# Where twelve experts' weights are loaded: before or behind a scatter of tokens, with three smaller reorderings

## The chip, the cores and the metric

The kernel runs on one core of a Trainium2 chip. The time is the device time of one execution in microseconds (us). The kernel before took 1134.19 us, the median of three runs (1133.14 to 1138.12). The engines are named as in the profile: PE is TensorE (PEld its weight load), DVE is VectorE, ACT is ScalarE, POOL is GpSimd, SP is SyncE. SPq and POOLq are the sequencers that issue transfers.

## The reference

A block of three parts over 1024 tokens (2 batches of 512) of width 512, all in float32:

```python
x = x + 0.5 * ffn(layernorm(x))      # "FFN 0"
x = x + attention(layernorm(x))      # 32 query heads, 8 key/value heads of 128, causal
x = x + 0.5 * ffn(layernorm(x))      # "FFN 1", the same weights

def ffn(h):                          # h: 1024 x 512
    shared = (silu(h @ Wg.T) * (h @ Wu.T)) @ Wd.T            # inner width 512
    p = softmax(h @ gate.T)                                  # 16 experts
    top = the 2 largest p of each token, scaled to sum to 1
    routed = sum over the 2 chosen experts e of top_e * ((silu(h @ G_e.T) * (h @ U_e.T)) @ D_e.T)   # inner width 128
    return routed + shared
```

## The kernel before, in words

All float32 products are made of three faster ones: each operand is cut into a high half (written by ACT with a copy to another type) and a low half (the difference, written by DVE or POOL), and PE multiplies high by high, low by high and high by low. So each weight block and each activation block has a high and a low tile (`_hi`, `_lo`).

**An FFN** (`feed_forward(n)` of each engine, n = 0 or 1) goes as follows. Layernorm in two halves of four token tiles (`normalise`, `turned_norm`), the first product of the shared experts (`first_gate_up`), then the router. PE computes the logits of both batches into two banks (`router`, L1443 and L1446), ACT copies each bank (`logT[0]` is named `wide`, `logT[1]` is named `sg` in the rows, L690), and PE turns them with small products (L1454) into one bank. DVE then finds the two best experts of each token (`router`, ending in `chosen`, L1059), PE counts with small products how many tokens stand ahead of each (`rank`, L1531 and L1535; its place is inside the shared product `gate_up(n, 1)`, ahead of the fifteenth next product, at `c == 1` of the second half), and DVE turns the counts into places in a table sorted by expert (`place`, ending in `rows`, L1081). POOL scatters the normalised rows with 16 indirect DMAs from `xn` to `x_rows` in device memory (L582). All the while PE works on the shared experts.

**The routed part** (`routed`) goes over 31 tiles of 128 sorted rows, each with one expert. In step j of PE's program the rows of tile j+1 are turned (`turn`, L1546; it waits for the load of that tile), tile j is multiplied by gate and up weights (L1585) and tile j-1 by the down weights (L1596). The expert of a tile is read at run time from a packed word (`places`). ACT cuts the tile's weights (`back`, L756, and `front`, L750); `back` waits until the weights are there, by a count on the semaphore `moe[n].weights`, which every landed expert raises by 16. In FFN 0 the steps with j < EARLY_TILES (7) wait only for the half of the experts that holds the tile's own, `there[k + 2]`; later steps wait for all sixteen. For the inputs used here the tiles 0 to 6 belong to experts 0 to 3, the tiles 7 to 9 to experts 4 and 5 and all later ones to experts from 6 up (worked out from the reference's router: 24 tiles hold tokens, 7 are padding).

**The order of transfers** is the order of SP's program; they share one hardware queue. In FFN 0 SP loads x and the first shared weights, clears `x_rows` from a zeroed piece of SBUF (7936 KB, L430; semaphore `once.cleared`), loads experts 0 to 7 (768 KB each, L435) with the third shared block between, waits for these eight, loads expert 8, waits for the scatter (`route[n].scattered`), loads the row tiles 0 to 3 (256 KB each, L404), then experts 9 to 15 with the row tiles 4 and 5 between them, and then stores result tiles (L409) and loads row tiles in turn. In FFN 1 all sixteen experts are loaded ahead of the wait for the scatter, in two batches of eight.

**The end of an FFN:** POOL gathers the two result rows of each token with 16 indirect DMAs (L593), DVE adds them to x (`combine(n, t)`: token tiles t and t+1, two parts each, L1209) and adds the shared down products (`add_down`, L1127). After FFN 1 the eight token tiles of x are stored in order (L506), each as soon as it is added.

Of the kernel before, what the change touches and what calls it, by code (L numbers as in the profile page):

```python
# [31 lines left out]
EARLY_TILES = 7  # L32
LOADED_HALF = NEXP // 2 * 16
# [3 lines left out]
EARLY = (1, 8)  # L37
RING = 4
# [29 lines left out]
def build(nc, x_in, ffn_w, gate_w, wq, wkv, wd, out):  # L68
    keep = ExitStack()
    with keep:  # L70
# [197 lines left out]
        def places(eng, it, loads=False):  # L268
# [6 lines left out]
            return at, [((word >> 4 * k + 3 & 1) + 1) * LOADED_HALF for k in range(RING + 2)]  # L275
# [107 lines left out]
        def _(sp):  # L383
# [27 lines left out]
            def feed_forward(n):  # L411
# [25 lines left out]
                for e in range(NEXP // 2):  # L437

                    if n == 0 and e == 4:
                        load_shared(n, 2)  # L440
                    load_expert(e)
                if n == 1:
                    load_shared(n, 2)

                sp.wait_ge(moe[n].weights, LOADED_HALF)
                if n == 0:

                    sp.wait_ge(once.cleared, 16)
                for e in range(NEXP // 2, NEXP // 2 + EARLY[n]):
                    load_expert(e)  # L450

                sp.wait_ge(route[n].scattered, 2 * TT * 16)
                for k in range(4):
                    load_tile(n, 0, k)


                left = range(NEXP // 2 + EARLY[n], NEXP)
                for e in left[:1]:
                    load_expert(e)
                load_tile(n, 1, 0)  # L460
                for e in left[1:3]:
                    load_expert(e)
                load_tile(n, 1, 1)
                for e in left[3:]:
                    load_expert(e)
                for k in range(4):
                    store_tile(n, 0, k)
                    if k < 2:
                        load_tile(n, 1, k + 2)
                with sp.Fori(2, TILES // 4) as it:  # L470
# [40 lines left out]
        def _(pool):  # L511
# [60 lines left out]
            def feed_forward(n):  # L572
                if n == 1:
                    low_gu(n, 0)
# [91 lines left out]
        def _(act):  # L666
# [20 lines left out]
            def router(n):  # L687
                for b in range(BATCH):
                    act.wait_ge(route[n].logits, b + 1)
                    nc.scalar.activation(logT[b], bank[1 + 2 * b][0:2 * NEXP, :],  # L690
                                         ACT.Copy).then_inc(route[n].out, 1)
# [47 lines left out]
            def routed(n):  # L739
# [19 lines left out]
                def step(it, k):  # L759
                    nonlocal at, there  # L760
                    j, par = 4 * it + k, k % 2
                    if j <= TILES - 2:
                        back(1 - par, at[k + 2], there[k + 2] if n == 0 and j < EARLY_TILES else 2 * LOADED_HALF)
# [18 lines left out]
                back(0, at[1], there[1] if n == 0 else 2 * LOADED_HALF)  # L782
# [138 lines left out]
            def feed_forward(n):  # L921
# [17 lines left out]
                shared(n, 0, 1)  # L939
                router(n)  # L940
# [911 lines left out]
```

## Time and profile before

| | us |
|---|---|
| median of the three runs | 1134.19 |
| the profiled execution, its own time | 1138.87 |
| its span from first to last instruction | 1136.8 |
| PE busy | 1094.1 (96% of the span) |
| DVE busy | 797.6 (70%) |
| ACT busy | 640.2 (56%) |
| POOL busy | 543.3 (48%) |

FFN 0 fills the span from its start to about 200 us, attention from there to about 950 us, FFN 1 the rest. The mean granted clock of TensorE is 0.991 of its full 2.4 GHz; the places where it is lower lie in the two FFNs. The share of the DMA engines is near its maximum over the first 90 us and again from about 956 to 1001 us, and small in attention. The profiled execution took 2.07 us more than its span and 4.68 us more than the median, so sums are made in its own time and then moved by 4.68 us.

### The profile page before, as it was taken

How to read it: one execution, taken by the hardware profiler on the slowest of the kernel's cores; microseconds unless marked ns; L12 is line 12 of the kernel's file. 1: busy time of each engine (PE TensorE's matmuls, PEld its weight loads, DVE VectorE, ACT ScalarE, POOL GpSimd, SP SyncE). 2: the span in 40 equal slices, each digit the busy share in tenths (PEclk: the TensorE clock that was granted, in tenths of full speed). 3: DMA queues.
4: the chain of work that ended last, by engine and by line, in shares of the span. 5: the costliest groups of instructions: out<-in, count | busy, mean ns of one | idle time of the engine just before them, and what ended most of it. 6: DMA issues, size and time to landing. Idle time of an engine off the chain costs nothing.

```text
span 1136.8 us, 22421 instructions
## 1 busy us (share of the span) xinstructions
PE 1094.1 (96%) x6584; PEld 944.0 (83%) x6584; DVE 797.6 (70%) x2139; ACT 640.2 (56%) x1737; POOL 543.3 (48%) x540
## 2 busy tenths in 40 slices
PE   8989999899999999999999999999999998989996
PEld 6867777688988998999898898899899996778875
DVE  6766867866667667667666676766766777668866
ACT  4356753466647556556656564755665655357750
POOL 1455648166436426426525543643642540456644
PEclk9899999999999999999999999999999999999998
DMA  9985656100200200110010020020010005955546
GB/s 354 417 332 184 184 189 222 56 1 1 94 1 2 93 0 0 37 55 0 37 55 0 0 92 0 0 92 0 0 37 1 1 2 201 382 195 178 186 159 203
DMA packets 38622, 114.85 MB, mean 101 GB/s; under 512 B 4384, under 2 KB 4384, under 8 KB 36512
## 3 DMA queue, kind: packets, MB, share of 16 engines
q1 hardware_dynamic: 33440, 97.30, 23.7%
q0 software_dynamic: 5120, 16.78, 4.3%
q8 instruction: 32, 0.52, 0.2%
q14 instruction: 30, 0.25, 0.1%
HBM read 79.20 MB, written 34.87 MB: 100 GB/s over the span
## 4 chain that ended last, share of the span: by engine, by line
PE 80%; DVE 6%; DMA 4%; ACT 3%; POOL 3%; issue 3%; POOLq 0%; DVEq 0%; SPq 0%; ACTq 0%
PE bank L1610 22%; PE bank L1649 13%; PE bank L1741 9%; PE bank L1682 8%; PE bank L1585 7%; PE bank L1623 6%; PE bank L1596 4%; PE bank L1499 3%; PE bank L1546 2%; DMA xn<-x_rows 2%; POOL yg L593 2%; POOL x_rows L582 1%; PE bank L1518 1%; PE bank L1737 1%; PE bank L1678 1%
## 5 line engine op out<-in xcount | busy, mean ns | idle before, releaser
L611 POOL TENSOR_TENSOR scores<-scores,pinv 128x512 f32<-128x512 f32 (+3 forms) x256 | 180.3, 738 | 205.3 <-DVE pinv L1317 205.3
L1216 DVE TENSOR_TENSOR pT_lo<-bank,pT_hi 128x512 fp32r<-128x512 f32 (+2 forms) x192 | 100.9, 553 | 92.7 <-ACT pT_hi L849 92.5
L554 POOL TENSOR_TENSOR tback_lo<-experts,tback_hi 128x768 fp32r<-128x768 f32 x62 | 114.2, 1843 | 69.5 <-ACT tback_hi L756 69.5
L878 ACT ACTIVATE scores<-scores,nmax 128x512 f32<-128x512 f32 (+3 forms) x256 | 140.5, 560 | 0.0
L1281 DVE CUSTOM_DVE_ANT_0 scores<-bank,causal 128x512 f32<-128x512 f32 (+3 forms) x256 | 112.1, 485 | 1.4 <-issue 0.4
L849 ACT ACTIVATE pT_hi<-bank 128x512 fp32r<-128x512 f32 (+2 forms) x192 | 87.0, 489 | 41.5 <-PE bank L1623 41.4
L1610 PE MATMUL bank<-xnT_hi,wqs_hi 128*128 128x512 f32 x256 | 102.7, 401 | 0.6 <-DVE vv_lo L1220 0.6
L1610 PE MATMUL bank<-xnT_lo,wqs_hi 128*128 128x512 f32 x256 | 101.3, 396 | 0.0
L1610 PE MATMUL bank<-xnT_hi,wqs_lo 128*128 128x512 f32 x256 | 101.2, 395 | 0.0
L1623 PE MATMUL bank<-ident,scores 128*128 128x128 f32 x640 | 90.9, 273 | 2.8 <-DVE pT_lo L1216 2.5
L1623 PEld LDWEIGHTS bank<-ident,scores 128*128 128x128 f32 x640 | 75.5, 141 | 11.8 <-DVE pT_lo L1216 2.7
L1231 DVE TENSOR_TENSOR x<-bank,x 128x512 f32<-128x512 f32 x112 | 76.2, 681 | 0.1
L1682 PE MATMUL bank<-kT_hi,qT_hi 128*128 128x512 f32 (+2 forms) x192 | 73.4, 382 | 1.6 <-DVE qT_lo L1220 1.6
L623 POOL TENSOR_TENSOR right_b_lo<-raw_d,right_b_hi 128x512 fp32r<-128x512 f32 x24 | 31.2, 1298 | 83.8 <-ACT right_b_hi L817 83.8
L825 ACT ACTIVATE left_a_hi<-bank 128x256 fp32r<-128x256 f32 x96 | 33.2, 381 | 63.1 <-PE bank L1737 63.1
L1741 PE MATMUL bank<-pT_hi,vv_hi 128*128 128x512 f32 (+2 forms) x192 | 66.0, 344 | 1.5 <-DVE pT_lo L1216 0.8
L1596 PE MATMUL bank<-experts,hT 128*128 x124 | 64.5, 601 | 1.5 <-ACT hT L768 1.5
L1682 PE MATMUL bank<-kT_hi,qT_lo 128*128 128x512 f32 (+2 forms) x192 | 65.1, 339 | 0.0
L1741 PE MATMUL bank<-pT_hi,vv_lo 128*128 128x512 f32 (+2 forms) x192 | 64.9, 338 | 0.0
L825 ACT ACTIVATE left_s_hi<-first_o 128x256 fp32r<-128x256 f32 x96 | 36.6, 412 | 50.3 <-DVE first_o L1245 50.3
L1741 PE MATMUL bank<-pT_lo,vv_hi 128*128 128x512 f32 (+2 forms) x192 | 64.9, 338 | 0.0
L582 POOL DMA_INDIRECT x_rows<-xn,rows x32 | 32.0, 1001 | 68.6 <-DVE rows L1081 59.5
(242 smaller groups left out, 3528.2 us busy)
## 6 DMA issues: line engine op xcount, KB each, us to landing
experts<-in_ffn_w SPq DMA_DIRECT2D x32, 768.0 KB, 11.9
xn<-x_rows SPq DMA_DIRECT2D x62, 256.0 KB, 2.8
y_rows<-xn SPq DMA_DIRECT2D x62, 256.0 KB, 2.0
raw_q<-in_wq SPq DMA_DIRECT2D x8, 1024.0 KB, 5.5
raw_d<-in_wd SPq DMA_DIRECT2D x8, 1024.0 KB, 4.8
x_rows<-experts SPq DMA_DIRECT2D x1, 7936.0 KB, 29.9
raw_w<-in_ffn_w SPq DMA_DIRECT2D x8, 768.0 KB, 6.0
raw_kv<-in_wkv SPq DMA_DIRECT2D x8, 512.0 KB, 3.4
```

The costliest lines, as they stand in the source:

```text
L554: nc.gpsimd.tensor_tensor(tback[par][1][:], experts[:, bass.ds(at + FRONT, GU - FRONT)], tback[par][0][:].bitcast(F32), ALU.subtract).then ...
L611: nc.gpsimd.tensor_tensor(s, s, pinv[k % 2][:, i:i + 1].to_broadcast([P, P * (i + 1)]), ALU.mult).then_inc(att.normed, 1)
L849: nc.scalar.activation(pT[0][:, lo_col:hi_col], bank[b][:, 0:hi_col - lo_col], ACT.Copy).then_inc(att.t_hi, 1)
L878: nc.scalar.activation(s, s, ACT.Exp, bias=nmax[par][:, i:i + 1], scale=-1.0, accum_out=psumr[par][:, i:i + 1]).then_inc(att.exp, 1)
L1216: nc.vector.tensor_tensor(pT[1][:, lo_col:hi_col], bank[b][:, 0:hi_col - lo_col], pT[0][:, lo_col:hi_col].bitcast(F32), ALU.subtract).then ...
L1281: nc.vector.tensor_tensor_reduce(sp_[par][:, TRI[i]:TRI[i + 1]], bank[bk][:, c:c + w], causal[:, 512 - w:512], -SCORE_SCALE, 3.0e38, ALU.a ...
L1596: last = nc.tensor.matmul(bank[6 + 1 - par][:], hT[:], experts[:, bass.ds(at[k] + GU, HID)], start=True, stop=True)
L1610: last = nc.tensor.matmul(into[:], w[a][:, c, :], xnT[z][:, c, b * SEQ:(b + 1) * SEQ], start=(m == 0), stop=(m == 3 * HC - 1))
L1623: last = nc.tensor.transpose(bank[b][:, at + (i - j) * P:at + (i - j + 1) * P], sp_[par][:, TRI[i] + j * P:TRI[i] + (j + 1) * P], ident[:])
L1649: last = nc.tensor.matmul(o_bank[:, half * 2 * P:(half + 1) * 2 * P], left(i, head_pair, b)[a][:, half * P:(half + 1) * P], right[WEIGHT[i ...
L1682: last = nc.tensor.matmul(bank[bk][:, c:c + P * (i + 1)], qT[a][:, i * P:(i + 1) * P], kT[b][z][:, 0:P * (i + 1)], start=(m == 0), stop=(m ...
L1741: last = nc.tensor.matmul(bank[1][:, j * P:SEQ], vv[bu][a][:, j, :], pT[z][:, COL[j]:COL[j] + SEQ - j * P], start=(j == 0 and m == 0), sto ...
```

## The change

The expert weights are now counted in quarters of four. In FFN 0 only experts 0 to 3 are loaded ahead of the scatter. The other twelve follow the first row tiles: expert 4, row tile 4, experts 5 and 6, row tile 5, expert 7, store of result tile 0, row tile 6, then (after waits for the clearing and for experts 4 to 7) experts 8 and 9, store 1, row tile 7, experts 10 and 11, store 2, a wait for experts 8 to 11, experts 12 and 13, store 3, experts 14 and 15. In FFN 1 all sixteen are still loaded ahead of the scatter, now in quarters, each with a wait for the ones before it. EARLY_TILES is 9, and an early step waits for the quarter of its tile's expert.

In FFN 0 the low half of the first shared weights is made by POOL (it was by POOL already in FFN 1). ACT copies the first batch's logits ahead of the first silu, the second batch's behind it. DVE makes the first low activations behind the choice of experts. `rank` stands at `c == 2`, three products later in PE's program. At the end `combine(n, 0)` is split around `multiply`, and the last `add_down` of FFN 1 is split: two of its four tiles ahead of `combine(1, 6)`.

```diff
-EARLY_TILES = 7
-LOADED_HALF = NEXP // 2 * 16
+EARLY_TILES = 9
+QUARTER = NEXP // 4
+LOADED_QUARTER = QUARTER * 16
+LOADED_ALL = NEXP * 16
...
-            return at, [((word >> 4 * k + 3 & 1) + 1) * LOADED_HALF for k in range(RING + 2)]
+            quarter = LOADED_QUARTER * (QUARTER - 1)
+            early = [(word >> 4 * (k - 1) if k else word << 4) & quarter for k in range(RING + 2)]
+            return at, [e + LOADED_QUARTER for e in early]
...
-                for e in range(NEXP // 2):
-                    if n == 0 and e == 4:
-                        load_shared(n, 2)
-                    load_expert(e)
+                def quarters_there(count):
+                    sp.wait_ge(moe[n].weights, count * LOADED_QUARTER)
+                def load_quarter(q):
+                    for e in range(QUARTER * q, QUARTER * q + QUARTER):
+                        load_expert(e)
+                load_quarter(0)
                 if n == 1:
-                    load_shared(n, 2)
-                sp.wait_ge(moe[n].weights, LOADED_HALF)
-                if n == 0:
-                    sp.wait_ge(once.cleared, 16)
-                for e in range(NEXP // 2, NEXP // 2 + EARLY[n]):
-                    load_expert(e)
+                    quarters_there(1)
+                    load_quarter(1)
+                load_shared(n, 2)
+                if n == 1:
+                    for q in (2, 3):
+                        quarters_there(q)
+                        load_quarter(q)
                 sp.wait_ge(route[n].scattered, 2 * TT * 16)
                 for k in range(4):
                     load_tile(n, 0, k)
-                left = range(NEXP // 2 + EARLY[n], NEXP)
-                for e in left[:1]:
-                    load_expert(e)
+                later = iter(range(QUARTER, NEXP) if n == 0 else ())
+                def load_later(count):
+                    for e in itertools.islice(later, count):
+                        load_expert(e)
+                if n == 0:
+                    quarters_there(1)
+                load_later(1)
                 load_tile(n, 1, 0)
-                for e in left[1:3]:
-                    load_expert(e)
+                load_later(2)
                 load_tile(n, 1, 1)
-                for e in left[3:]:
-                    load_expert(e)
+                load_later(1)
                 for k in range(4):
                     store_tile(n, 0, k)
                     if k < 2:
                         load_tile(n, 1, k + 2)
+                    if k % 2 == 0 and n == 0:
+                        if k == 0:
+                            sp.wait_ge(once.cleared, 16)
+                        quarters_there(2 + k // 2)
+                    load_later(2)
...  (POOL)
             def feed_forward(n):
-                if n == 1:
-                    low_gu(n, 0)
+                low_gu(n, 0)
...  (ACT)
-                shared(n, 0, 1)
-                router(n)
+                router(n, 0)
+                gate(n, 0)
+                router(n, 1)
+                high(n, 0)
...  (DVE)
-                    low_gu(n, 0)
...
-                shared(n, 0, 1)
+                multiply(n, 0)
                 then = router(n)          # now ends with low(n, 0)
...
-                combine(n, 0)
+                combine(n, 0, (0,))
                 multiply(n, SLOTS - 2)
+                combine(n, 0, (1,))
...
             combine(1, 4)
+            add_down(1, SLOTS - 1, range(0, HALF // 2))
             combine(1, 6)
-            add_down(1, SLOTS - 1)
+            add_down(1, SLOTS - 1, range(HALF // 2, HALF))
...  (PE)
-                        if half == 1 and s == 1 and c == 1:
+                        if half == 1 and s == 1 and c == 2:
                             rank(n)
```

The order of SP's transfers in FFN 0 from the third shared block on, before (`experts` are the weights, `xn<-x_rows` is a load of a row tile, `y_rows<-xn` a store of a result tile):

```order
L397 DMA raw_w<-in_ffn_w 128x1536
L435 DMA experts<-in_ffn_w 128x1536 x5
L404 DMA xn<-x_rows 128x512 x4
L435 DMA experts<-in_ffn_w 128x1536
L404 DMA xn<-x_rows 128x512
L435 DMA experts<-in_ffn_w 128x1536 x2
L404 DMA xn<-x_rows 128x512
L435 DMA experts<-in_ffn_w 128x1536 x4
L409 DMA y_rows<-xn 128x512
L404 DMA xn<-x_rows 128x512
```

And the same stretch of the changed kernel, up to the last weights:

```order
L401 DMA raw_w<-in_ffn_w 128x1536
L408 DMA xn<-x_rows 128x512 x4
L439 DMA experts<-in_ffn_w 128x1536
L408 DMA xn<-x_rows 128x512
L439 DMA experts<-in_ffn_w 128x1536 x2
L408 DMA xn<-x_rows 128x512
L439 DMA experts<-in_ffn_w 128x1536
L413 DMA y_rows<-xn 128x512
L408 DMA xn<-x_rows 128x512
L439 DMA experts<-in_ffn_w 128x1536 x2
L413 DMA y_rows<-xn 128x512
L408 DMA xn<-x_rows 128x512
```

Five loads of experts have left the place ahead of the first row tiles, and behind row tile 7 (the last row shown) there are still experts 10 to 15; row tile 8 follows them.

On ACT, around the first silu of an FFN (`sg<-bank 128x512`), before:

```order
L683 ACTIVATE xnT_hi<-bank 128x4x128 x4
L720 ACT_TABLE_LOAD
L720 ACTIVATE sg<-bank 128x512
L726 ACTIVATE ab_hi<-sg 128x512
L690 ACTIVATE wide<-bank 32x512
L690 ACTIVATE sg<-bank 32x512
```

And in the changed kernel:

```order
L697 ACTIVATE xnT_hi<-bank 128x4x128 x4
L703 ACTIVATE wide<-bank 32x512
L733 ACT_TABLE_LOAD
L733 ACTIVATE sg<-bank 128x512
L703 ACTIVATE sg<-bank 32x512
L739 ACTIVATE ab_hi<-sg 128x512
```

The copies of the logits (`wide` and `sg` with 32x512) stood behind the high half of the first activations (`ab_hi`); now one stands ahead of the table load and one ahead of `ab_hi`.

## Rows read from the trace of the kernel before

**Rows 1.** The page's first line, and the whole execution's span.

```profile
span 1136.8 us, 22421 instructions
```

**Rows 2.** The chain that ended last, 28 to 100 us: start, us, what.

```profile
28.45 6.45 PE bank L1499 x15
...
58.86 5.41 DMA x_rows<-xn,rows
64.28 2.71 DMA xn<-x_rows
...
77.17 10.49 DMA xn<-x_rows
...
95.22 0.44 PE bank L1546 x4
...
98.06 0.44 PE bank L1546 x4
```

**Rows 3.** Timeline of SP's queue behind the scatter of FFN 0.

```profile
66.08 0.43 SPq L435 DMA_DIRECT2D experts<-in_ffn_w  x1
...
70.08 2.44 SPq L435 DMA_DIRECT2D experts<-in_ffn_w  x4
```

**Rows 4.** Issues by window (KB, us to landing): 70.05 to 70.5, 71.7 to 72.5.

```profile
experts<-in_ffn_w SPq DMA_DIRECT2D x1, 768.0 KB, 9.9
...
experts<-in_ffn_w SPq DMA_DIRECT2D x2, 768.0 KB, 13.5
```

**Rows 5.** Windows: us, engines' busy time, then PEclk, DMA share, GB/s.

```profile
65.00:66.00 1.00, 0.00 (x0) 0.00 (x0) 0.00 (x0) 0.00 (x0) 0.00 (x0) 1.00 0.68 117
...
76.00:80.00 4.00, 4.00 (x32) 3.47 (x31) 3.27 (x6) 3.35 (x9) 2.17 (x2) 1.00 1.05 430
...
84.00:87.70 3.70, 0.55 (x2) 0.00 (x0) 1.40 (x3) 0.84 (x1) 2.12 (x2) 1.00 1.03 396
87.70:92.40 4.70, 4.70 (x22) 3.56 (x23) 1.64 (x4) 2.19 (x5) 0.33 (x1) 0.65 0.32 119
```

**Rows 6.** Timeline of FFN 0's start: first low weights, table load, the logits' turn.

```profile
13.62 1.22 DVE L1106 TENSOR_TENSOR wgu_lo<-raw_w,wgu_hi 128x1024 fp32r<-128x1024 f32 x1
...
22.37 1.28 ACT L720 ACT_TABLE_LOAD   x1
...
26.18 1.06 PE L1454 MATMUL bank<-fold,wide 32*128 32x16 f32 x8 [0.67 <-ACT wide L690]
```

**Rows 7.** POOL's low half in FFN 1; a DVE instruction beside POOL's work in FFN 0.

```profile
952.11 2.41 POOL L538 TENSOR_TENSOR wgu_lo<-raw_w,wgu_hi 128x1024 fp32r<-128x1024 f32 x1 [17.67 <-ACT wgu_hi L704]
...
72.02 1.22 DVE L1168 TENSOR_TENSOR tfront_lo<-experts,tfront_hi 128x256 fp32r<-128x256 f32 x1
```

**Rows 8.** The chain in FFN 1, behind the turned logits.

```profile
969.86 5.21 PE bank L1499 x15
...
1004.61 1.03 issue
```

**Rows 9.** Timeline of SP's queue and POOL in FFN 1.

```profile
973.64 4.29 SPq L435 DMA_DIRECT2D experts<-in_ffn_w  x8
...
1003.00 5.44 SPq L404 DMA_DIRECT2D xn<-x_rows  x6
...
998.47 0.97 POOL L582 DMA_INDIRECT x_rows<-xn,rows  x1 [0.30 <-issue]
```

**Rows 10.** Issues by window, us to landing: 977 to 978 (weights), 997.1 to 997.4 (scatter).

```profile
experts<-in_ffn_w SPq DMA_DIRECT2D x2, 768.0 KB, 18.5
...
x_rows<-xn,rows POOLq DMA_INDIRECT x1, 4.0
```

**Rows 11.** Timeline of the two FFNs' ends.

```profile
179.84 2.08 DVE L1209 SCALAR_TENSOR_TENSOR x<-yg,wtop,x 128x512 f32<-128x512 f32 x3 [0.56 <-DMA yg<-y_rows,rows]
...
184.05 0.47 PE L1518 MATMUL bank<-wdn_late_hi,ab_hi 128*128 128x512 f32 x1 [1.26 <-DVE ab_lo L1139]
...
1131.66 2.48 DVE L1127 SCALAR_TENSOR_TENSOR x<-bank,x 128x512 f32<-128x512 f32 x4
```

More of the change, by code:

```diff
@@ L1 @@
+import itertools
 from contextlib import ExitStack
@@ L36 @@
 DOWN_AT = {s: DOWN_ORDER.index(s) for s in DOWN_ORDER}
-EARLY = (1, 8)
 RING = 4
@@ L685, in turned_norm, with router @@
                                          ACT.Copy).then_inc(norm[n].hi, 1)
[L687 to L691, printed above, removed]
+            def router(n, b):
+                act.wait_ge(route[n].logits, b + 1)
+                nc.scalar.activation(logT[b], bank[1 + 2 * b][0:2 * NEXP, :],
+                                     ACT.Copy).then_inc(route[n].out, 1)
             def weigh(n):
@@ L762, in step @@
                     if j <= TILES - 2:
-                        back(1 - par, at[k + 2], there[k + 2] if n == 0 and j < EARLY_TILES else 2 * LOADED_HALF)
+                        back(1 - par, at[k + 2], there[k + 2] if n == 0 and j < EARLY_TILES else LOADED_ALL)
                     if j <= TILES - 2:
@@ L781, in routed @@
                 at, there = places(act, 0, loads=True)
-                back(0, at[1], there[1] if n == 0 else 2 * LOADED_HALF)
+                back(0, at[1], there[1] if n == 0 else LOADED_ALL)
                 act.wait_ge(ffn[n].dn_lo, BEFORE // 2)
@@ L1060, in router @@
                 nc.vector.tensor_tensor(below_top[:], top8[:, :, 1], top8[:, :, 0], ALU.subtract).then_inc(s.sub, 1)
+                low(n, 0)
                 return then
@@ L1114, in low_dn, with add_down @@
                                         ALU.subtract).then_inc(ffn[n].dn_lo, 1)
-            def add_down(n, s):
+            def add_down(n, s, tiles=range(HALF)):
                 f = ffn[n]
-                for t in range(HALF):
+                for t in tiles:
                     tile = HALF * (s % 2) + t
@@ L1197, in routed, with combine @@
                 tile_steps(step)
-            def combine(n, t):
-                for m in range(2):
+            def combine(n, t, parts=(0, 1)):
+                for m in parts:
                     for tile in (t, t + 1):
```

## The prediction

> **What bounds the kernel now.** I read the span first [rows 1], then the chain of waits. In attention the chain is a stream of matrix products with no transfer in it, and nothing there is edited, so only the two FFNs count. In FFN 0 the reader is to see four things in the chain [rows 2]: fifteen products of 0.43 us (6.45 us) ahead of `rank`, the last scatter (issued 58.86, landed 5.41 later, at 64.27), the first row tile behind it (2.71), and then a row tile, number 6, that takes 10.49 us: issued 77.17, there at 87.66. The timeline of SP's queue and the times to landing say why: seven experts were issued between 66.08 and 72.5 [rows 3], the last of them landed 13.5 us after its issue, at 85.7 [rows 4], and tile 6 stood behind it in one queue. In the windows [rows 5] the DMA engines are full meanwhile (430 GB/s), PE works 0.55 us of 3.7, and then its clock is down (mean 0.65 over 4.7 us). From 95.22 on a tile costs 2.84 us (98.06 - 95.22) [rows 2], and PE is the bound again.
>
> Below, T0 is the moment the scatter has landed and SP goes on: 64.28 before.
>
> **Part 1, T0 comes earlier.** Three edits work on it.
> - DVE no longer makes `wgu_lo` (1.22 us, some 1.1 of it in its stream) [rows 6]; POOL makes it in 2.41 [rows 7] while it has nothing else. Had POOL begun only where DVE did, it would be done 1.2 later; but it can start as soon as ACT has cut the high half, while DVE still normalises. If that cover were gone, 1.2 us of PE's first products would be the price. The second half of the layernorm and PE's logits move up by 1.1.
> - The turn of the logits began at 26.18 behind ACT's copies [rows 6] and the shared product at 28.45 [rows 2]. ACT was free at 22.37, where it loaded the table [rows 6]. Now it is free at 21.3, waits some 1.1 for the first batch's logits, then copy (0.6), table load (1.28), silu (0.6) and second copy (0.6): 25.5. Half of the turn (2.27 / 2 = 1.1) follows: 26.6. Gain 1.85 for PE, the 1.1 included.
> - `rank` stands behind 18 products instead of 15. In FFN 0 fifteen took 6.45 us, all at half clock; in FFN 1 they took 5.21, half clock for only part of it [rows 2, 8]. Eighteen take 7.7 at half clock throughout, 4.2 at 0.235 each at full clock, and 5.21 + 0.7 = 5.9 as in FFN 1. So `rank` starts at 34.3, 30.8 or 32.5 instead of 34.9. I take 32.5, as PE's turn of the logits then waits for nothing longer than FFN 1's does: gain 2.4, ends 0.6 and 4.1.
> - The moved low half may slow DVE, whose normalising instructions now run beside POOL. In the trace a DVE instruction of 128x256 takes 1.22 us beside POOL's `tback_lo` [rows 7], as long as four times the elements take alone [rows 6]; it reads two tiles of SBUF, the normalising one reads one. Bounds 0 to 1.9 us; I take 0. The Trainium skill (GPSIMD Engine Reference, its table of the engine) says that VectorE contends with GpSimd for SBUF in instructions with two SBUF inputs or in a 2-port mode; were the normalising instruction in that mode, the whole 1.9 would be paid and the sum below would rise by it.
> - The last scatter landed 5.41 us after its issue while an expert was in flight [rows 2]; a scatter in FFN 1 with no weights in flight took 4.0 [rows 10]. Gain 1.4, ends 0 and 2. The issues themselves are POOL's own time and don't change.
>
> T0 falls to 64.28 - 2.4 - 1.4 = 60.5. PE, shifted by 2.4 as well, is done with its shared work before the first tile arrives (64.4 - 2.4 against 60.5 + 2.7), so the whole 3.8 counts there.
>
> **Part 2, the weights behind T0.** Five more experts, 3.9 MB, stand behind T0: twelve instead of seven. The three ahead of row tile 5 and the one behind it land as their counterparts did: the one issued at 70.08 took 9.9, T0 + 15.7 [rows 3, 4]. Three more experts took until 85.7, so one costs (85.7 - 80.0) / 3 = 1.9 us of the full queue, and a row tile or a result tile, a third of it, 0.63. Tile 6 is now early (its own issue was at T0 + 12.9). But row tile 8 is issued behind expert 15. Ahead of it, after T0 + 14.9 (0.8 us of landing taken off), stand eight experts (15.2 us), tiles 6 and 7 and results 0 to 3 (3.8) and itself (0.6): 34.5, and 0.8 to land, T0 + 35.4. The two waits for a quarter each empty the queue. From issue to the first bytes an empty queue needs about 1.4 us (tiles issued at 64.28, the window from 65 to 66 a third full [rows 2, 5]), and the wait sees a landing 0.8 us after its bytes; stores and tiles fill part, so I count 2.9 for both, ends 0 and 5. Tile 8 is there at T0 + 38.3 = 98.8.
>
> PE wants it in step 7. Before, PE had run dry in step 5 at 84.5 [rows 5], T0 + 20.2; two tiles on, step 7 could turn at T0 + 25.9, so PE idles over 12 us. Before, the turn of step 7 stood at 95.2 [rows 2], its own stall and slow clock included. Late by 3.6. No weights are late for ACT by then: tiles 7 to 9 need experts 4 and 5 (T0 + 15.7), tile 10 needs all sixteen a step and a half after tile 8.
>
> The clock: an idle stretch of 3.2 us was followed by a mean clock of 0.65 over 4.7 us [rows 5], so by 3.3 us at 1.2 instead of 2.4 GHz, a loss of 1.6; the early stretch of FFN 0 stayed down for all fifteen products, 6.5 us, worth 3.2 [rows 2]. After 12 us of idling I take 2.4. It comes on top, since the 95.2 holds the old one already.
>
> The Trainium skill (DMA: Bandwidth & Descriptors, Specifications) puts a core's HBM limit at about 358 GB/s. The trace does not agree: it shows 430 and 396 GB/s in this stage [rows 5]. By the page the 9.4 MB of twelve experts would take 26.4 us instead of 22.8 and tile 8 would be 3.6 us later still, an estimate from that page.
>
> **Part 3, the ends.** At FFN 0's end DVE multiplied behind four additions of 0.69, three of them in one run, and PE waited 1.26 us for what followed [rows 11]; two of the four now stand between the product and its low half, whose high half takes ACT 0.7 meanwhile. PE gains 0.7, but DVE's stream after it waits for the next gathers; I take 0.5, ends 0 and 0.8. At FFN 1's end four shared additions (2.48) follow the last gathered ones [rows 11]; two now fill a wait for the gather: 1.2 off the end, ends 1.0 and 1.3. In FFN 1's own middle nothing waits for the split.
>
> **Part 4, FFN 1's weights.** Here all sixteen stay ahead of the scatter, but two more waits empty the queue. Before, eight were issued from 973.64 [rows 9] and the last landed 18.5 after its issue, at 996.4 [rows 10], with the last scatter issued at 998.47 and SP free at 1003.00, 4.5 later [rows 9]. With the queue emptied once more the last weights land near 998 to 1000, beside the last scatters, whose landing then is nearer to FFN 0's 5.4. PE's slack there is 1.0 us, idle already [rows 8]. The logits' copy gains 0.5, the three products cost 0.7, nothing in sum. I take +0.8, ends -0.6 and +2.5.
>
> **Sum.** +3.6 + 2.4 - 0.5 - 1.2 + 0.8 = +5.1 us. In the profiled execution's time 1138.87 + 5.1 = 1144.0; the median stood 4.68 lower, so 1139.3.
>
> **Rivals.**
> - The early chain pays for the weights. If the clock stays up (`rank` 4.1 earlier) and the waits cost nothing, T0 is 58.8 and tile 8 is there at 94.2: -1.0, clock +1.7, ends -1.7, FFN 1 nothing: -1.0, so 1133.2. For it: stores and tiles lie between the quarters. Against it: the small products of the turn, behind which the clock fell in both FFNs, remain [rows 2, 8].
> - On the other side, faster. A row tile is not held by the weights ahead of it but by the load on the engines, and lands in about 2.7 us as the first did [rows 2] once fewer weights are queued at a time (never more than four). Then step 7 comes at T0 + 25.9 = 86.4, 8.8 earlier than 95.2, and with the ends and FFN 1 -9.7: 1124.5. It decides from the point where tile 8 lands less than about 6 us after its issue. Against it: tile 6 landed 2 us after the last expert, in the order of issue.
> - Heavier collisions. The clock stays low for both measures (+0.8), the waits cost 5 (+2.1), T0 gains only 2.7 (+1.1), FFN 1 pays 2.5 (+1.7): +10.8, 1145.0. A quarter's wait also stops SP's stores, so DVE's result copies could stall behind it.
> - The change doesn't bring T0 forward at all, because `rank` moved back and the clock is down throughout: 1143.1.
>
> **How the numbers follow.** The forecast has 0.50, with 1136.5 to 1142.5 as its own range; the first rival 0.20, the second 0.07, the third 0.18, the fourth 0.05. A measurement of this kernel can tell about 0.5% from no change, that is 5.7 us: faster is below 1128.5, slower above 1139.9. Faster is the second rival, 0.07. Same is the first rival and a little over half of the forecast's, 0.20 + 0.27 = 0.47. Slower is the rest, 0.23 + 0.18 + 0.05 = 0.46. The range reaches into both neighbours: 1132.5 to 1146.0.
>
> **What would show it.** In the changed kernel's trace: the first row tiles issued near 60.5; `rank` near 32.5; the scatters landing in 4 us; row tile 8 with some 9 us to landing and PE waiting for it 10 us or more around 90 to 99, followed by a low clock; two dips of GB/s between T0 + 16 and T0 + 29; in FFN 1 SP's first row tile between 1003 and 1005 plus the shift; one wait of DVE for the gather filled at the end. The forecast is wrong if PE's wait for row tiles behind T0 is below 6 us in sum, or if T0 has not moved.

## The result and the profile after

The changed kernel takes 1150.62 us, the median of 8 runs (1148.17 to 1153.83). The kernel before took 1134.27 us, the median of 8 (1133.14 to 1138.12), and 1135.1 to 1135.2 in the three later groups of runs. The ratio is 1.0142, with a 95% interval of 1.0124 to 1.0161: slower by 16.3 us. The prediction was 1139.3 us, with a range of 1132.5 to 1146.0. It is wrong: too low by 11.3 us and outside its range. The profiled execution of the changed kernel took 1148.42 us (span 1146.6, mean clock 0.986), 2.2 us below its own median. That of before took 1138.87, 4.6 above its median.

The chain of waits of the changed kernel in FFN 0 (start in us, duration, what):

```profile
25.98 5.94 PE bank L1516 x18
31.97 0.86 PE bank L1552 x8
57.19 2.72 DMA x_rows<-xn,rows
59.92 2.65 DMA xn<-x_rows
...
78.22 9.15 DMA experts<-in_ffn_w
...
90.46 9.25 DMA xn<-x_rows
...
99.75 1.12 PE bank L1563 x4
...
101.72 1.92 PE bank L1602 x9
103.64 1.71 PE bank L1613 x2
105.34 0.46 PE bank L1563 x4
...
106.28 1.07 PE bank L1602 x9
...
108.21 0.44 PE bank L1563 x4
```

Beside [rows 2] the reader sees the early chain work: the products start at 25.98 instead of 28.45, `rank` (L1552) at 31.97 instead of 34.90, and the last scatter lands 2.72 us after its issue instead of 5.41. So T0 is 59.92 instead of 64.28. Then comes the new stall. The last load of the third quarter, issued at 78.22, lands 9.15 us later; SP's timeline has its own wait for it from 79.29 to 87.40, 8.1 us. Row tile 8, issued at 90.46, lands 9.25 us later. Step 7 turns at 99.75; before it was 95.22. The turn of step 8 follows at 105.34, 5.59 us behind that of step 7, where a step at full clock takes 2.84 [rows 2]. PE has no pause in it and waits for no transfer: its products run at half clock, as the windows below show, and that costs 2.75 us. The next turn is at 108.21, 2.87 later.

What PE waited for between 60 and 110 us in the changed kernel (us in total, times, longest):

```profile
PE bank L1563 <- DMA xn<-x_rows: 15.4, 3, 13.3
```

And its windows (us, then each engine's busy time, the granted clock, DMA share, GB/s):

```profile
90.00:92.00 2.00, 0.00 (x0) 0.00 (x0) 0.00 (x0) 0.00 (x0) 0.00 (x0) 0.90 0.96 329
92.00:100.00 8.00, 0.25 (x1) 0.26 (x2) 0.00 (x0) 0.00 (x0) 0.00 (x0) 0.50 1.01 391
100.00:104.00 4.00, 4.00 (x18) 3.77 (x18) 1.13 (x3) 1.46 (x4) 0.00 (x0) 0.50 0.33 127
...
1008.00:1016.00 8.00, 0.47 (x3) 0.04 (x1) 1.43 (x1) 1.15 (x2) 1.72 (x1) 0.83 0.50 195
1016.00:1020.00 4.00, 3.86 (x12) 3.20 (x13) 2.46 (x5) 0.77 (x2) 0.07 (x1) 0.50 0.60 215
```

PE stands 13.3 us at one stretch, the DMA engines are full (1.01), and behind it PE works 4 us of 4 at half clock. The last two rows show the same of PE in FFN 1 (idle, then at half clock), where [rows 8] had an idle time of 1.03 us only. The chain there:

```profile
1007.09 1.39 PE bank L1535 x6
1008.47 7.67 issue
1016.14 1.09 PE bank L1563 x4
1017.23 2.57 PE bank L1535 x6
```

SP's queue in the same kernel (start, us, queue, line, operation, count):

```profile
959.85 13.79 SPq L439 DMA_DIRECT2D experts<-in_ffn_w  x8
973.74 0.41 SPq L401 DMA_DIRECT2D raw_w<-in_ffn_w  x1
981.54 16.31 SPq L439 DMA_DIRECT2D experts<-in_ffn_w  x8
1013.34 0.80 SPq L408 DMA_DIRECT2D xn<-x_rows  x2
```

In [rows 9] the last eight experts were issued in 4.3 us from 973.64. Now their issues last from 981.54 to 997.85, because the last four wait until the third quarter has landed, at 995.95. The last scatter is issued at 1003.60 and SP goes on at 1013.34, 9.74 us later instead of 4.5. This is the place that the prediction priced at 0.8 us.

### The profile page after: what moved, and what is told of

Same layout as the page of the kernel before. It is cut to its first block, busy times and chain, and to the rows that moved or that the text cites. A ratio compares the mean times of both kernels' runs of the same rounds, so it can differ in the third digit from the quotient of the medians.

```text
span 1146.6 us, 22419 instructions
## 1 busy us (share of the span) xinstructions
PE 1095.2 (96%) x6584; PEld 945.2 (82%) x6584; DVE 797.3 (70%) x2138; ACT 641.3 (56%) x1737; POOL 544.9 (48%) x541
## 4 chain that ended last, share of the span: by engine, by line
PE 82%; DVE 6%; DMA 5%; issue 3%; ACT 2%; POOL 2%; SPq 1%; DVEq 0%; POOLq 0%; ACTq 0%
PE bank L1627 22%; PE bank L1666 13%; PE bank L1758 9%; PE bank L1699 8%; PE bank L1602 6%; PE bank L1640 6%; PE bank L1516 4%; PE bank L1613 4%; PE bank L1563 2%; PE bank L1535 2%; DMA xn<-x_rows 2%; DMA experts<-in_ffn_w 2%; POOL x_rows L596 1%; PE bank L1754 1%; PE bank L1695 1%
## 5 line engine op out<-in xcount | busy, mean ns | idle before, releaser
L1563 PEld LDWEIGHTS bank<-ident,xn 128*128 128x128 f32 x248 | 31.3, 144 | 56.3 <-issue 37.1
L1178 DVE TENSOR_TENSOR xT_lo<-bank,xT_hi 128x512 fp32r<-128x512 f32 x62 | 42.8, 691 | 41.0 <-ACT xT_hi L759 40.9
```

## The experiments

Before the runs, a way to compare traces in three pieces that don't depend on when a stage began. T0 is SP's first row tile in FFN 0. "Rest of FFN 0" is from there to the first statistics of the next layer norm. "FFN 1's start" is from its first scatter to the first nine main products of a tile. Each stage's number is from one profiled execution. The medians were taken in four groups of runs, in which the kernel before had 1134.27, 1135.12, 1135.19 and 1135.08 us, so differences of medians across groups can be off by about 1 us; the ratios are each to the kernel before of their own group.

| kernel | T0 | rest of FFN 0 | FFN 1's start | median us |
|---|---|---|---|---|
| before, first profile | 64.28 | 124.70 | 33.48 | 1134.27 |
| before, second profile | 63.39 | 122.14 | 32.84 | 1134.83 |
| `chain_only` | 65.83 | 121.56 | 35.70 | 1135.18 |
| `chain_pool_late` | 61.97 | 121.92 | 35.91 | 1132.69 |
| `chain_nowait1` | 62.02 | 121.18 | 32.47 | 1131.5 |
| `ffn0_eight` | 64.58 | 122.47 | 39.14 | 1140.0 |
| `ffn1_halves` | 60.29 | 135.68 | 35.86 | 1147.28 |
| `after_pool_late` | 60.35 | 133.42 | 36.97 | 1148.99 |
| `tile8_first` | 60.46 | 133.88 | 40.18 | 1149.87 |
| `chain_rank1` | 62.45 | 123.49 | 36.68 | 1133.46 |
| `chain_no_tails` | 62.92 | 121.51 | 33.15 | 1134.49 |
| `chain_nowait1_rank1` | 61.92 | 121.89 | 33.53 | 1130.72 |
| after, first profile | 59.92 | 135.16 | 41.10 | 1150.62 |
| after, second profile | 62.24 | 138.30 | 40.03 | 1150.62 |

**1. The kernel before, again** (`before_again`, no edit).

> The kernel before, unchanged, profiled a second time. Theory: its executions differ by the stretches that TensorE spends at half clock, and the profiled one (1138.87 us, 4.7 above the median) was a long one of its kind, so a second profile lies between 1133 and 1138 us with the difference sitting in the granted clock of some stretch, and the median stays at 1134.3 +-1. Rival: profiling itself adds some 4 us, then this profile too reads 1138 to 1140 us.

Measured: profiled at 1133.95 us (span 1132.0), median 1134.83 (1132.55 to 1138.74), ratio 1.0011 (0.9996 to 1.0027). So the first profile was a long execution of its kind, not one lengthened by profiling. The table says where: 0.9 us in T0 and 2.56 in the rest of FFN 0. Two rows of the second profile's chain:

```profile
77.68 8.86 DMA xn<-x_rows
...
92.48 0.44 PE bank L1546 x4
```

Row tile 6 took 8.86 us instead of 10.49 [rows 2], but it was also issued later; counted from T0 it landed only 0.2 us sooner, and PE's longest wait for it was 3.7 us instead of 3.2. The difference is the clock: no half clock followed, and from the turn behind tile 6 to that of step 7 it was 5.9 us (86.59 to 92.48) instead of 7.5. Step 7 turned at 92.48 instead of 95.22. In this trace and the seven others with nine experts ahead of FFN 0's scatter, the first profile left out, the rest of FFN 0 is 121.2 to 123.5 us. The 95.22 on which the prediction built its sum was not typical.

**2. FFN 1 with two batches of eight** (`ffn1_halves`).

```
                 load_quarter(0)
                 if n == 1:
-                    quarters_there(1)
                     load_quarter(1)
                 load_shared(n, 2)
                 if n == 1:
-                    for q in (2, 3):
-                        quarters_there(q)
-                        load_quarter(q)
+                    quarters_there(2)
+                    load_quarter(2)
+                    load_quarter(3)
```

> The changed kernel, but in FFN 1 the sixteen experts go out in two batches of eight as before; FFN 0 keeps twelve behind the scatter. Theory (the extra waits in FFN 1 push the last quarter of weights to 995.95 us, among the last scatters, which land 9.7 us after issue; PE then idles 7.7 us instead of 1.0): SP gets past the scatters about 4.5 us after the last one is issued, and the time falls by 6 to 7 us against the changed kernel, to 1144 us. Rival (the scatters of FFN 1 are late for another reason, rank at its later place): rank costs 0.7 us at most and the time stays above 1149 us.

Measured: 1147.28 us (1143.11 to 1149.61, 6 runs), ratio to before 1.0108 (1.0088 to 1.0129), so 3.3 us below the changed kernel (3.9 by the two ratios), half of what was expected or a little more. The trace shows the mechanism (SP past the scatters 4.80 us after the last one, FFN 1's start 35.86 instead of 41.10). That start didn't return to before's 33.48, though: a part of the loss may not be the waits'. Experiment 10 comes back to it.

**3. FFN 0 with nine ahead and seven behind** (`ffn0_eight`).

```
-EARLY_TILES = 9
+EARLY_TILES = 7
...
+                if n == 0:
+                    load_shared(n, 2)
+                    load_quarter(1)
+                    quarters_there(2)
+                    sp.wait_ge(once.cleared, 16)
+                    load_expert(2 * QUARTER)
...
-                later = iter(range(QUARTER, NEXP) if n == 0 else ())
+                later = iter(range(2 * QUARTER + 1, NEXP) if n == 0 else ())
...
-                        quarters_there(2 + k // 2)
-                    load_later(2)
```

> The changed kernel, but FFN 0 issues nine experts ahead of the scatter and seven behind, with one wait, as before; FFN 1 keeps its quarters. Theory (row tile 8 behind twelve experts costs 7 us of FFN 0, while the chain to rank gives some 3 and the split tail 1.5): scatter landed near 61, PE's step 8 starts near 93 instead of 101.7, the time falls by 9 to 10 us to 1141 us. Rival (twelve behind the scatter are what brings T0 forward, by quicker scatters): T0 stays near 63, time 1144 us.

Measured: 1140.0 us (1137.53 to 1142.46), ratio 1.0043 (1.0028 to 1.0059): 10.6 us below the changed kernel. The rest of FFN 0 falls from 135.2 to 122.5. The edit takes back the place of the weights, SP's waits between them and EARLY_TILES at once; no run kept twelve experts behind the scatter without the waits, so the share of each isn't shown. T0 stood at 64.58, not near 61: the rival's place, 2 us of it for a reason that neither theory had (the next experiment).

**4. The chain and the ends alone** (`chain_only`): the edits of 2 and 3 together.

> The changed kernel with both FFNs' weights loaded as before: only the shorter chain to rank, GpSimd's low half, and the split tails are left. Theory (the two weight edits cost 10 and 6.5 us and add up): 1150.6 - 16.5 = 1134, less what the tails gain, so 1128 us, 5 to 7 below before. Rival (the gain at the chain is lost to the half clock, or to a later wait for row tiles): T0 earlier by 3 us but the time within 2 us of before, 1132 to 1135 us.

Measured: 1135.18 us (1130.78 to 1138.55, 12 runs), ratio 0.9993 (0.998 to 1.0007). The weights' two edits cost 15.4 us (1150.62 - 1135.18; 16.9 by the ratios), that is all or nearly all of the loss. But what is left gives nothing, where 5 to 7 us were expected. The trace (of an execution of 1138.55 us, the longest of the twelve) has T0 at 65.83, later than before, and its chain begins with a row that no earlier chain had, "8.87 3.97 DVE xn L1029 x4". The four normalising instructions of the first half took 3.97 us instead of 1.92. Here are these instructions (durations min, median and max in ns, first and last start in us) in the first and the second profile of the changed kernel, each followed by GpSimd's low half in the timeline (start, us):

```profile
L1034 DVE TENSOR_SCALAR xn<-x,mv,rstd x4: 539/541/545, 8.8 to 10.1; 128x512 f32<-128x512 f32 x4
```

```profile
10.23 2.69 POOL L553 TENSOR_TENSOR wgu_lo<-raw_w,wgu_hi 128x1024 fp32r<-128x1024 f32 x1 [6.15 <-ACT wgu_hi L717]
```

```profile
L1034 DVE TENSOR_SCALAR xn<-x,mv,rstd x4: 533/540/2568, 9.2 to 12.6; 128x512 f32<-128x512 f32 x4
```

```profile
9.43 2.54 POOL L553 TENSOR_TENSOR wgu_lo<-raw_w,wgu_hi 128x1024 fp32r<-128x1024 f32 x1 [5.34 <-ACT wgu_hi L717]
```

In the first, GpSimd began after DVE's last normalising instruction had begun. In the second it began 0.2 us into them, and one of them took 2568 ns instead of 540, about as long as GpSimd's own. The two don't share the slowness: GpSimd's took 2.54 us there, against 2.39 where it ran alone (experiment 6), and DVE's one instruction bore the rest. The Trainium skill (SBUF — State Buffer, Who interferes with whom) says of a DVE instruction in a 2-port mode that whichever of the two engines issues first gets the port pair that they share for its whole instruction, and that the other is blocked. These rows agree with such a lock (2.03 us more for one DVE instruction); that this instruction runs in that mode no row shows.

**5. The changed kernel, again** (`after_again`, no edit).

> The changed kernel, unchanged, profiled a second time. Theory: its first profile was one of its short executions, in which GpSimd's first low half (begun at 10.23 us) did not meet DVE's first normalising instructions (1.91 us for four); in its usual execution it does, and they take 3.96 as in the profiles of two of the variants, so this profile shows 3.9 and a time of 1150 to 1151 us. Rival (the collision is rare and the spread is the clock's): 1.91 us again.

Measured: one run, with 3.94 us for the four (the rows above), as expected. Its time was 1155.19 us, beyond the 1150 to 1151 expected: the rest of FFN 0 took 3.1 us longer than in the first profile as well, which the collision doesn't explain. Of the six profiles with GpSimd's early low half and no guard (the two of the changed kernel, `chain_only`, `ffn0_eight`, `ffn1_halves`, `tile8_first`) five show the 3.9 us. The one that doesn't is the changed kernel's first.

**6. The changed kernel with GpSimd held back** (`after_pool_late`).

```
                 pool.wait_ge(ffn[n].gu_hi, e + 1)
+                if n == 0 and e == 0:
+                    pool.wait_ge(norm[0].mul, HALF)
```

> The changed kernel, but GpSimd begins the first low half only when DVE has issued its last normalising instruction of the first half. Theory (the collision costs 2.0 us in most executions): the four normalising instructions take 1.91 us, GpSimd ends some 0.5 us later than without a collision, and the median falls by 1.5 to 2 us to 1149 us. Rival (nothing of it reaches the end, as PE waits for row tile 8 anyway): T0 earlier by 1.5, time unchanged at 1150.6 us.

Measured: 1148.99 us (1148.86 to 1151.73), ratio 1.0124 (1.0104 to 1.0144); 1.91 us for the four, products from 26.40. It is 1.6 below the changed kernel as expected, but the intervals of the ratios overlap, so by itself this is a direction. T0 (60.35) is no earlier than in the changed kernel's first profile, which had no collision either.

**7. The chain alone with GpSimd held back** (`chain_pool_late`): `chain_only` with the edit of 6.

> The chain and the tails alone, weights as before, with GpSimd's first low half behind DVE's normalising instructions. Theory (the collision ate the 2 us that the shorter chain gives): rank near 32 to 33 us, time 2 us below the variant without the wait, 1133.2 us, 2 below before. Rival (the gain also goes at the half clock behind the turn of the logits and at the slower first scatters): the time stays at 1135 us.

Measured: 1132.69 us (1130.19 to 1135.88, 12 runs), ratio 0.9974 (0.9957 to 0.9991), 2.5 below `chain_only`. T0 falls from 65.83 to 61.97, and not all of that is the guard's: the eighteen products behind the turn took 5.93 us in `chain_only`, most of them at half clock, and about 4.3 here, all at full clock. That 1.5 us comes and goes between executions (4.39 us in `ffn1_halves` and `tile8_first`, which have no guard, 5.93 in `after_pool_late`, which has one). In two kernels, then, the medians with the two engines kept apart were 1.6 and 2.5 us lower, and the traces show 2.0 at the place itself. The 2.5 is not clear of the noise by itself either, as the intervals of the two ratios overlap.

**8. Row tile 8 ahead of experts 12 to 15** (`tile8_first`).

```
                         quarters_there(2 + k // 2)
+                    if k == 2 and n == 0:
+                        load_tile(n, 2, 0)
                     load_later(2)
...
-                with sp.Fori(2, TILES // 4) as it:
+                for k in range(4):
+                    if k or n:
+                        load_tile(n, 2, k)
+                    store_tile(n, 1, k)
+                with sp.Fori(3, TILES // 4) as it:
```

> The changed kernel, but in FFN 0 row tile 8 is issued ahead of experts 12 to 15 instead of behind experts 12 to 15. Theory (row tile 8 waits for the experts ahead of it in SP's queue, and row tile 9 is next to wait): PE's turn of step 7 moves from 99.75 to near 92, the next one stalls behind the weights in its place, and 2 to 3 us are gained: 1148 us. Rival (the row tile is held by the full engines, not by its place): it still lands 7 us or more after its issue and less than 1 us is gained.

Measured: 1149.87 us (1147.78 to 1152.04, 4 runs), ratio 1.0128 (1.0105 to 1.0151), not to be told from the changed kernel. SP's queue in this kernel:

```profile
88.90 0.33 SPq L408 DMA_DIRECT2D xn<-x_rows  x1
89.27 0.91 SPq L439 DMA_DIRECT2D experts<-in_ffn_w  x2
```

and the end of the stall in its chain of waits:

```profile
92.50 10.19 DMA xn<-x_rows
102.69 0.04 issue
102.74 1.11 PE bank L1569 x4
...
104.70 1.58 PE bank L1608 x9
```

The longest wait of PE halves (6.5 instead of 13.3 us), but the sum over all waits for row tiles is 13.2 instead of 15.4. Row tile 9, now the one behind the experts, takes 10.19 us, and step 8 begins its main products 1.6 us earlier than in the changed kernel (104.70 against 106.28). Row tile 8, now ahead of the last experts, landed 2.7 us after its issue at 88.90, and step 7 turned at 91.62, where 92 was expected. So its place in the queue decides when a row tile lands, but the cost of FFN 0 is not the order of one tile: the bytes must pass, and whatever stands behind them waits. The expected 2 to 3 us did not come.

**9. FFN 1's sixteen experts without a wait** (`chain_nowait1`): `chain_pool_late` without its `quarters_there(2)` in FFN 1.

> The short chain with weights as before (GpSimd's low half behind the normalising), and in FFN 1 all sixteen experts issued without any wait between them. Theory (the later FFN 1's weights go out, the longer they lie among the scatters): the last eight go out some 6 us earlier, the last weights land before the last scatters, the last scatter lands in about 4.0 us instead of 5.3, PE's idle time ahead of FFN 1's first tile falls from 3.1 to about 2, and the time is 1 to 2 us below the same kernel with the wait (1132.7), 1131.2 us. Rival (a scatter's landing is set by its own queue): it still lands in 4.5 to 5.3 us and the time is the same, 1132.7 us.

Measured: 1131.5 us (1129.7 to 1134.78, 12 runs), ratio 0.9964 (0.995 to 0.9977), 1.2 below `chain_pool_late`, where the intervals overlap. Its chain ahead of FFN 1's first tile, and below it that of `chain_pool_late`:

```profile
998.16 0.65 issue
998.81 0.63 PE bank L1559 x4
999.43 1.41 PE bank L1531 x6
```

```profile
997.85 3.12 issue
1000.97 0.63 PE bank L1560 x4
1001.59 2.37 PE bank L1532 x6
```

The last scatter landed 2.72 us after its issue instead of 5.26. Over all traces the last scatter of FFN 1 took 6.0 to 9.7 us with quarters (five), 3.6 to 6.4 with two batches (seven), and 2.7 and 3.9 without a wait. The order is the theory's: the earlier the weights go out, the sooner the last scatter lands.

**10. Rank behind 15 products** (`chain_rank1`): in `chain_pool_late`, `c == 2` becomes `c == 1`.

> The short chain with weights as before (GpSimd's low half behind the normalising), rank behind 15 products instead of 18, as before. Theory: the three products are 0.7 us at full and 1.3 at half clock, and DVE's next low half (1.22 us) no longer meets the first scatter (1.26 to 1.88 us instead of 1.16): T0 falls by 1 to 1.8 us, the time by 1 to 2 us to 1131.2 us, against the same kernel with 18 (1132.7). Rival: PE then waits for the choice of experts, as rank needs DVE's chosen, and nothing is gained.

Measured: 1133.46 us (1129.84 to 1137.55, 12 runs), ratio 0.998 (0.9966 to 0.9994): no gain against 1132.69. But the detail is real. The first scatter on GpSimd and DVE's second low half, in the changed kernel with 18 products and then in this one with 15:

```profile
35.98 1.87 POOL L596 DMA_INDIRECT x_rows<-xn,rows  x1 [23.06 <-DVE rows L1097]
...
35.59 1.22 DVE L1122 TENSOR_TENSOR wgu_lo<-raw_w,wgu_hi 128x1024 fp32r<-128x1024 f32 x1
```

```profile
35.57 1.17 POOL L593 DMA_INDIRECT x_rows<-xn,rows  x1 [22.01 <-DVE rows L1094]
...
35.80 1.23 DVE L1119 TENSOR_TENSOR wgu_lo<-raw_w,wgu_hi 128x1024 fp32r<-128x1024 f32 x1 [0.53 <-ACT wgu_hi L714]
```

With 18 products DVE's low half starts first, and the scatter ends 1.04 us after it (37.85 against 36.81). With 15 the scatter starts first and takes 1.17. From the first to the last of the sixteen issues it is 21.2 us in the changed kernel and 19.9 here and before. The count of products doesn't settle it alone: it was 20.3 us in `chain_no_tails` with 18 and 20.6 in `chain_nowait1_rank1` with 15. What `rank` gains by this was lost again in this execution (1137.55 us, the longest of the twelve): the last scatter landed 7.0 us after its issue, and T0 was 62.45.

There is also a floor that neither the theory nor its rival had. GpSimd waits for `once.cleared` ahead of its first scatter (L590 of this kernel). In `chain_pool_late`, with 18 products, the chain ahead of the first scatter is no longer `rank` but the clearing of `x_rows`:

```profile
4.34 29.90 DMA x_rows<-experts
...
35.16 1.26 POOL x_rows L593
```

The clearing landed at 34.24 us, and `rows` was written at the same moment (34.07 to 34.24). In `chain_no_tails` and in `chain_nowait1_rank1` the clearing also ended last, and the first scatter came at 35.45 and 35.46. So an earlier `rank` has nothing left to gain there while the clearing takes 30 us; the changed kernel's first scatter, at 35.98, is within 1 us of this floor.

To what experiment 2 left: with two batches in FFN 1 and 18 products its start was 35.70, 35.91 and 35.86 us, against 33.48 and 32.84 before. In `chain_pool_late` the last scatter landed later (5.26 against 4.53) and PE, idle for 3.12 us instead of 1.03, then made the six products behind the wait in 2.37 us, where six at full clock take 1.39 (the row at 1007.09 above). The spread between executions is as large (`chain_no_tails`, with the same code there, had 33.15, and `chain_rank1` with 15 products 36.68), so how much of these 2 us is the edit's stays open.

**11. The ends whole again** (`chain_no_tails`): `chain_pool_late` with `combine(n, 0)` and the last `add_down` in one piece.

> The short chain with weights as before (GpSimd's low half behind the normalising), with both FFNs' ends as in the kernel before (combine and add_down whole). Theory by the prediction (the ends give 0.5 and 1.2 us): 1.7 us slower than with the split ends, 1134.4 us. Rival (the gathers, whose times scatter by more than that, end last, and the split gives under 0.5 us): 1132.7 to 1133.2 us.

Measured: 1134.49 us (1129.71 to 1138.01, 12 runs), ratio 0.9991 (0.9974 to 1.0007). That is 1.8 us above `chain_pool_late`, where the prediction's 1.7 was expected. The intervals of the two ratios overlap, so neither the size nor that there is a gain is proven.

**12. No wait in FFN 1 and rank behind 15** (`chain_nowait1_rank1`).

> Both: FFN 1's sixteen experts without a wait, and rank behind 15 products. Theory: the two gains lie in different FFNs but for rank's in FFN 1, and add up to 2 to 3 us: 1130 us, 5 below before. Rival (PE's idle time ahead of FFN 1's first tile lowers its clock whichever way, and eats what FFN 1 gains): 1131.5 us.

Measured: 1130.72 us (1129.52 to 1134.01, 12 runs), ratio 0.9963 (0.995 to 0.9976). It doesn't differ from `chain_nowait1`. Both are faster than before by 0.36%, 3.6 to 4.4 us, less than the 0.5% that were named as the bound. They have the lowest medians of all the kernels here.

## Why the prediction was wrong

**T0 comes earlier: the direction held, the collision was taken at nothing.** The turn of the logits, `rank` and the scatter came as worked out or better in the first profile: `rank` at 31.97 (forecast 32.5), the last landing in 2.72 us (4.0), T0 59.92 (60.5). A part of that is the execution: between the two second profiles (63.39 before; 62.24 changed, with the collision) T0 moves by 1.2 us only. The step that failed is the one on DVE beside POOL: "Bounds 0 to 1.9 us; I take 0". In five of six profiles it was 2.0, beyond the upper bound. The prediction had set the rule of the Trainium skill beside it (GPSIMD Engine Reference, Specifications) with the right price, and followed the argument that the normalising instruction reads only one tile of SBUF. The rule's other half, the 2-port mode, was the one that mattered, if the rule is the cause; the runs show only the standing instruction. Held back, the median is 1.6 and 2.5 us lower (experiments 6 and 7). The sixteen scatters also took 1.3 us longer to issue in the changed kernel; the prediction said that "the issues themselves are POOL's own time and don't change". And it had no term for the clearing of `x_rows`, which holds the first scatter until 35.2 to 35.5 us (experiment 10).

**The weights behind T0: the mechanism was right and the size nearly so.** Row tile 8 behind expert 15, forecast at T0 + 38.3, landed at T0 + 39.8; it took 9.25 us ("some 9"), PE waited 13.3 ("10 us or more"), and the clock was 0.50 behind it: 2.75 us of loss where 2.4 was forecast. SP stood 8.1 us for the third quarter, and the traffic dipped to 55 GB/s between 87 and 88 us, T0 + 27, where the prediction had one of its two dips. One reading in it is loose: the window from 65 to 66 us was "a third full" by its 117 GB/s, while the share in the same row is 0.68, and the 1.4 us to the first bytes and the 2.9 for the two waits rest on the former. No run measures those waits alone. FFN 0 as a whole was forecast 5.5 us longer than in before's own profile, and was 6.1 (195.08 against 188.98).

**The baseline was the second step that failed.** "The median stood 4.68 lower, so 1139.3" takes the surplus of one profiled execution to be a constant that every kernel carries. Of the 4.8 us between the two profiles' spans, 0.9 lay in T0 and 2.56 in the rest of FFN 0, the very stretch that the change replaces, most of it (1.6) the half clock behind row tile 6. Once PE waits 13 us for another tile, that surplus isn't there to subtract. Against the second profile, step 7 turns 7.3 us late (99.75 - 92.48), not 4.5. The changed kernel's first profile was a short one of its kind, without the collision.

**FFN 1's waits: the third step that failed, and the largest.** Forecast +0.8, ends -0.6 and +2.5. Measured: the start of FFN 1 lasts 39.1 to 41.1 us with quarters in four traces and 37.0 in the fifth (mean 39.5), 32.5 to 36.7 without in nine (mean 34.4), so some 5 us more; by the medians 3.3 (experiment 2) and 4.8 (1140.0 - 1135.18). The prediction let one more empty queue cost 1.6 to 3.6 us and had the last weights land near 998 to 1000, some 20 us behind the first scatter (979.12 in that trace). But the last quarter could only be issued from 995.95 on, once the third had landed, and its last load landed near 1013, 29 us behind the first scatter (983.63). SP stood 12.5 us for the third quarter, which had the scatters beside it, and 7.4 for the second, which had not. So a batch cut in two cost more here than the empty moment between; that it was the scatters which stretched the third quarter fits this, and no run shows it by itself.

**The ends.** The measured 1.8 us agrees with the 1.7 foretold, within a noise that is as large (experiment 11).

**Sum.** From 1139.3: 2.7 for the baseline, some 2.0 for the collision, some 4.2 for FFN 1 (5 instead of 0.8) and 0.6 for FFN 0 (6.1 instead of 5.5) make 1148.8, against 1150.6 measured. The first three rest on a few traces each, with an error near 1 us; the 1.8 us that are left are not assigned.

**The rivals.** That row tiles aren't held by the weights ahead of them fell: the tile took 9.25 us behind the last experts and 2.7 ahead of them (experiment 8). That the early chain pays fell: the median of the early chain and the ends together is 2.5 us below before's where GpSimd is held back, the weights' cost 15. That T0 doesn't move fell for the changed kernel, but would have been right of `chain_only`. The heavier collisions came nearest (1145.0), with the right place in FFN 1 and too small a price. The Trainium skill's bound of 358 GB/s for a core (DMA: Bandwidth & Descriptors, Specifications) did not hold in the changed kernel either: 391 GB/s over 8 us in its windows.

## What to carry to other kernels

Weights that move behind a point where the engine waits cost their bytes there, and the time that they leave unused ahead of it doesn't come back: the changed kernel's queue moved 309 GB/s between 30 and 60 us where before's second profile moved 409. A wait between batches is priced by when the next batch can go out at all, with what else is then in flight, not by the gap it leaves. And before a forecast is shifted from a profile to a median, ask in which stretch that profile's surplus lies, and whether the change leaves that stretch standing.

## What the runs showed of the hardware

- A normalising instruction of DVE that met GpSimd's two-input subtraction took 2568 ns instead of 540. Whether they meet was decided by tenths of a microsecond and differed between two executions of one kernel (GpSimd began at 10.23 and at 9.43 us, DVE's four at 8.76 and at 9.22).
- It works the other way round too. GpSimd's first scatter took 1.87 us when DVE's 1.22 us subtraction had started 0.39 us ahead of it, and 1.17 when that started 0.23 behind it.
- The last scatter of a stage landed in 2.72 us with few weights in flight, 3.6 to 7.2 with some, and 6.0 to 9.74 in FFN 1 with quarters, where the last experts are issued some 8 us ahead of it.
- The same eighteen products took 5.93 us in some executions and 4.39 in others, by the granted clock, with the same code ahead of them (`after_again` and `ffn1_halves` in FFN 0).
- Two profiles of one kernel differ by 4.8 us in span (1136.8 and 1132.0) with no edit, and by 6.8 for the changed one (1146.6 and 1153.4).
